# Adder layers: 36 pairs of maps a layer summed by accumulating DMAs, ring of six tiles

**Profile.** How to read it: one execution, slowest core, us unless ns; L and a number is a source line. 1 busy time by engine, 2 the same in 40 slices (tenths; PEclk the granted TensorE clock), 3 DMA queues, 4 the chain that set the end, 5 groups by cost and what they waited for, 6 DMA issues and landing times. The chain is left out here.

```text
span 3720.5 us, 56351 instructions
## 1 busy us (share of the span) xinstructions
PE 3069.2 (82%) x22760; PEld 1107.1 (30%) x22760; DVE 2943.9 (79%) x2396; ACT 2816.8 (76%) x2475; POOL 909.7 (24%) x980
## 2 busy tenths in 40 slices
PE   5777469999999999899999999985676776776666
PEld 3555322222222222322332252222222222222222
DVE  5888658999999998499999999952666656656565
ACT  4777238999999998499999999942655656656664
POOL 2000010000000000000000000003777777777775
PEclk7777679999999999999999999987787777877767
DMA  4000000000000000000000000002131231232211
GB/s 154 17 1 1 1 1 1 1 1 1 1 1 1 1 1 1 1 1 1 2 1 1 1 2 1 1 17 45 52 76 52 59 74 54 58 71 57 59 53 43
DMA packets 103999, 90.21 MB, mean 24 GB/s; under 512 B 84641, under 2 KB 85153, under 8 KB 103745
## 3 DMA queue, kind: packets, MB, share of 16 engines
q0 software_dynamic: 28672, 58.78, 5.6%
q1 hardware_dynamic: 68256, 26.63, 2.8%
q10 hardware_dynamic: 6816, 1.16, 0.2%
HBM read 66.53 MB, written 19.96 MB: 23 GB/s over the span
## 5 line engine op out<-in xcount | busy, mean ns | idle before, releaser
L1570 PE MATMUL PS<-adder_layer_Z,c_second 128*32 128x512 f32 x14144 | 1560.9, 594 | 32.6 <-DVE adder_layer_Z L1698 23.1
L1630 ACT ACTIVATE adder_layer_Z<-adder_layer_CP,AN 128x4096 f32 (+1 forms) x406 | 1480.6, 3723 | 21.1 <-PE PS L1570 21.0
L1680 DVE TENSOR_SCALAR adder_layer_Z<-adder_layer_CP,AW 128x4096 f32 (+1 forms) x478 | 1095.4, 2349 | 59.2 <-ACT adder_layer_CP L1626 58.9
L2073 POOL DMA_INDIRECT sampler_G<-neighbours,sampler_IDX x896 | 853.6, 953 | 343.5 <-issue 272.8
L1570 PEld LDWEIGHTS PS<-adder_layer_Z,c_second 128*32 128x32 f32 x14144 | 471.8, 110 | 1091.4 <-issue 930.2
L1698 DVE SCALAR_TENSOR_TENSOR adder_layer_Z<-adder_layer_CP,AW,adder_layer_Z 128x4192 f32<-128x4192 f32 x120 | 550.2, 4585 | 20.2 <-issue 20.2
L2340 ACT ACTIVATE sampler_HY<-PS,G_grids 128x512 f32<-128x512 f32 x512 | 308.9, 686 | 227.7 <-PE PS L2218 143.9
L1533 POOL MEMSET P<- 128x272 f32 x2 | 0.7, 326 | 1839.1 <-PE PS L1592 1839.1
L1630 ACT ACTIVATE P<-adder_layer_CP,AN 128x4096 f32 x84 | 312.7, 3722 | 0.0
L1570 PE MATMUL PS<-P,c_second 128*32 128x512 f32 x2368 | 283.1, 592 | 0.0
L2227 PE MATMUL PS<-sampler_HXM,G_grids 32*128 32x512 f32 x128 | 96.8, 845 | 193.2 <-DVEq L2151 192.2
(11 more groups left out here) (371 smaller groups left out, 2752.8 us busy)
## 6 DMA issues: line engine op xcount, KB each, us to landing
sampler_G<-neighbours,sampler_IDX POOLq DMA_INDIRECT x896
neighbours<-P SPq DMA_DIRECT2D x16, 578.0 KB, 6.9
neighbours<-sampler_HT SPq DMA_DIRECT2D x232, 32.0 KB, 2.0
X<-in_x SPq DMA_DIRECT2D x4, 512.0 KB, 6.6
out<-X SPq DMA_DIRECT2D x8, 256.0 KB, 3.3
c_second<-const_second SPq DMA_DIRECT2D x1, 1008.0 KB, 10.5
W<-in_w SPq DMA_DIRECT2D x1, 896.0 KB, 8.7
WB<-in_l SPq DMA_DIRECT2D x1, 864.0 KB, 4.4
```

The lines of the kernel that those rows point to most:

```text
L1570: mm = t.matmul(PS[32 * b:32 * b + 32, 2 * q + half, :], K["adder_out"][:, 32 * i:32 * i + 32], tile(slot)[:, c:c + BANK], start=start, st ...
L1630: a.activation(by_image(slot), seen(ty, tx), ACT.Relu, bias=ANf[:, weight(ty, tx, o)]).then_inc(z_act, 1)
L1680: return v.tensor_scalar(by_image(slot), seen(ty, tx), AWf[:, weight(ty, tx, o)], 0.0, ALU.subtract, ALU.max)
L2073: g.indirect_dma_start(G[th % RING][:, k, :], None, tables[b], bass.IndirectOffsetOnAxis(ap=IDX[:, b % 2, step, k:k + 1], axis=0))\
```

**Old kernel.**

- median of three runs: 3728.78 us
- the profiled execution: its own time / its span: 3722.34 us / 3720.5 us
- TensorE (PE) busy: 3069.2 us, 82%
- VectorE (DVE) busy: 2943.9 us, 79%
- ScalarE (ACT) busy: 2816.8 us, 76%
- GpSimd (POOL) busy: 909.7 us, 24%
- mean granted TensorE clock: 0.874 of full speed

**Task.**

```python
def _adder3x3(x, w):
    N, C, H, W = x.shape
    xp = jnp.pad(x, ((0, 0), (0, 0), (1, 1), (1, 1)))
    patches = jnp.stack([xp[:, :, i:i + H, j:j + W] for i in range(3) for j in range(3)], axis=2)
    patches = patches.reshape(N, C * 9, H, W).transpose(0, 2, 3, 1)
    wf = w.reshape(w.shape[0], -1)
    def per_co(wc):
        return -jnp.sum(jnp.abs(patches - wc), axis=-1)
    out = jax.lax.map(per_co, wf)
    return jnp.transpose(out, (1, 0, 2, 3))

out = _adder3x3(_conv3x3(x, conv1_w, stride=1), add1_w)
out = jax.nn.relu(_bn_train(out, bn1_g, bn1_b))
out = _adder3x3(_conv3x3(out, conv2_w, stride=1), add2_w)
out = _bn_train(out, bn2_g, bn2_b)
return jax.nn.relu(out + x)
```

**Change tried.**

`MERGED` goes from 20 to 14 a row of taps and `SLOTS` from 7 to 6. For 12 other output channels a row (36 a layer) the maps of taps 0 and 1 leave the ring: ScalarE makes one in `target` (the padded buffer P2, which was the seventh slot), VectorE the other in `other` (the network's buffer X), and a DMA issued by GpSimd adds the 2 MB of `other` to `target`; TensorE then reads `target` alone. The loop has 150 tiles and 12 sums. The contents of X are stored to DRAM at the start of the first adder layer and loaded back in the second.

```diff
--- before.py
+++ after.py
@@ -42,7 +42,8 @@
 NDENSE = TAPS - NTAP
 GK = DG * NTAP
 CHUNK = 2
-SLOTS = 7
+SLOTS = 6
+SENT = 12
@@ -51,7 +52,7 @@
-MERGED = 20
+MERGED = 14
 COST_DVE, COST_CHAIN, COST_ACT = 2.3, 4.8, 3.65
 TILE = 4 * 33 * W
 CPROWS = 4 * 33 + 2
@@ -61,6 +62,12 @@
 def merged(o):
     return o * MERGED // CH != (o + 1) * MERGED // CH
+
+
+def away():
+
+    others = [o for o in range(CH) if not merged(o)]
+    return [others[len(others) * j // SENT + 1] for j in range(SENT)]
 def shared(tiles, dve=0.0, act=0.0):
@@ -78,12 +85,32 @@
 def adder_tiles():
-    tiles = []
+    tiles, sent = [], away()
     for o in range(CH):
         for taps in ([(0, 1), (2,)] if merged(o) else [(0,), (1,), (2,)]):
-            if (o, taps[0]) not in AHEAD:
+            if (o, taps[0]) not in AHEAD and not (o in sent and taps[0] < 2):
                 tiles.append((o, taps))
-    return shared(tiles)
+    n = len(tiles)
+    at = [n * (j + 1) // SENT - 1 for j in range(SENT)]
+    made = {}
+    for j in range(SENT):
+        made.setdefault((at[j - 1] + 3) % n, []).append((sent[j], 1, "dve"))
+        made.setdefault((at[j - 1] + SLOTS + 1) % n, []).append((sent[j], 0, "act"))
+    out, dve, act = [], 0.0, 0.0
+    for r, (o, taps) in enumerate(tiles):
+        if len(taps) > 1 or dve + COST_DVE <= act + COST_ACT:
+            dve += COST_DVE + COST_CHAIN * (len(taps) - 1)
+            out.append((o, taps, "dve"))
+        else:
+            act += COST_ACT
+            out.append((o, taps, "act"))
+        for _, _, e in made.get(r, []):
+            if e == "dve":
+                dve += COST_DVE
+            else:
+                act += COST_ACT
+    return out, {at[j]: (j, sent[j]) for j in range(SENT)}, \
+        {r: [(sent.index(o), o, tx) for o, tx, _ in made[r]] for r in made}
 def late_tiles():
@@ -278,6 +305,7 @@
 def program(nc, A, C, out):
+    kept = nc.dram_tensor("kept", [128, NB * PX], F32).ap()
     tables = [nc.dram_tensor(f"neighbours{b}", [HALVES * DG * NENT, 4 * CG], F32).ap() for b in range(NB)]
     outer = ExitStack()
     with outer:
@@ -1445,7 +1473,7 @@
             def run(st, sb, sem):
                 CP = sb("CP", [128, CPROWS, WP])
-                Z = sb("Z", [128, SLOTS - 1, TILE])
+                Z = sb("Z", [128, SLOTS, TILE])
                 last = P2[:, :, :, :].rearrange("p b y x -> p (b y x)")
                 SO = XP[:, :, :, :].rearrange("p b y x -> p (b y x)")
                 padded_sum = SO[:, 0:HP * WP].rearrange("p (y x) -> p y x", x=WP)
@@ -1466,7 +1494,11 @@
                 AWf = AW[layer][:, :, :].rearrange("p t o -> p (t o)")
                 ANf = AN[layer][:, :, :].rearrange("p t o -> p (t o)")
-                tiles, late = adder_tiles(), late_tiles()
+                tiles, sums, extra = adder_tiles()
+                late = late_tiles()
+                target, other = last[:, 0:NB * PX], X[:, :]
+                t_free, o_free, t_made, o_made, gone, back, asked = (
+                    sem(n) for n in ("t_free", "o_free", "t_made", "o_made", "gone", "back", "asked"))
                 flat_late = [t for quarter in late for t in quarter]
                 early = [(o, tx, 0, "act" if q == 1 else "dve") for q, (o, tx) in enumerate(AHEAD)]
                 PER_SLOT = len(tiles) // SLOTS
@@ -1496,7 +1528,7 @@
                     return used_early(n % SLOTS) + 3 * PER_SLOT + n // SLOTS + 1
                 def tile(slot):
-                    return last[:, 0:TILE] if slot == SLOTS - 1 else Z[:, slot, :]
+                    return Z[:, slot, :]
                 def by_image(slot):
                     return tile(slot).rearrange("p (b f) -> p b f", b=NB)[:, :, 0:PX]\
@@ -1518,7 +1550,20 @@
                     y = 33 * (k // 2) + 1 + 16 * (k % 2)
                     return CP[:, y:y + 16, 1:W + 1]
+                def plane(t):
+                    return t.rearrange("p (b y x) -> p b y x", b=NB, x=W)
+
                 with nc.Block() as blk:
+                    @blk.sync
+                    def _(sp):
+                        if not layer:
+                            sp.dma_start(kept, X[:, :]).then_inc(back, 16)
+                            sp.wait_ge(back, 16)
+                        else:
+                            sp.wait_ge(gone, 16 * 3 * SENT)
+                            sp.dma_start(X[:, :], kept).then_inc(back, 16)
+                            sp.wait_ge(back, 16)
+
                     @blk.gpsimd
                     def _(g):
                         if quantiser:
@@ -1529,6 +1574,16 @@
                         g.wait_ge(c_ps, NBANK)
                         g.memset(padded_sum, 0.0)
                         g.drain().then_inc(ready, 1)
+                        with g.Fori(0, 3, 1) as ty:
+                            for j in range(SENT):
+                                g.wait_ge(t_made, ty * SENT + (j + 1))
+                                g.wait_ge(o_made, ty * SENT + (j + 1))
+                                g.sem_inc(asked, 1)
+                                g.dma_start(target.rearrange("p (a f) -> p a f", a=2),
+                                            other.rearrange("p (a f) -> p a f", a=2),
+                                            max_dma_last_dim=8192, accum_op=ALU.add).then_inc(gone, 16)
+                                g.wait_ge(gone, ty * (16 * SENT) + 16 * (j + 1))
+                                g.sem_inc(o_free, 1)
                         g.wait_ge(s_ps, NBANK)
                         g.memset(P2[:, :, 0:HP:HP - 1, :], 0.0)
                         g.memset(P2[:, :, 1:H + 1, 0:WP:WP - 1], 0.0)
@@ -1562,15 +1617,20 @@
                                               pixels(2 * b + half), start=True, stop=True, skip_group_check=True)
                         mm.then_inc(sum_ps, 1)
-                        def add_map(slot, o, start=False):
+                        t.sem_inc(t_free, 1)
+
+                        def add(z, step, o, start=False):
                             q, i = o // NI, o % NI
                             for half in range(2):
                                 for b in range(NB):
-                                    c = TILE // NB * b + BANK * half
+                                    c = step * b + BANK * half
                                     mm = t.matmul(PS[32 * b:32 * b + 32, 2 * q + half, :],
-                                                  K["adder_out"][:, 32 * i:32 * i + 32], tile(slot)[:, c:c + BANK],
+                                                  K["adder_out"][:, 32 * i:32 * i + 32], z[:, c:c + BANK],
                                                   start=start, stop=False, skip_group_check=True)
-                            mm.then_inc(z_free[slot], 1)
+                            return mm
+
+                        def add_map(slot, o, start=False):
+                            add(tile(slot), TILE // NB, o, start).then_inc(z_free[slot], 1)
                         for n, (o, tx, ty, e) in enumerate(early):
                             t.wait_ge(z_dve if e == "dve" else z_act, made_early[e][n])
@@ -1581,6 +1641,10 @@
                             for r, (o, taps, e) in enumerate(tiles):
                                 t.wait_ge(z_dve if e == "dve" else z_act, made(ty, r, e))
                                 add_map(r % SLOTS, o)
+                                if r in sums:
+                                    j, o = sums[r]
+                                    t.wait_ge(gone, ty * (16 * SENT) + 16 * (j + 1))
+                                    add(target, PX, o).then_inc(t_free, 1)
                         n = 0
                         for q, quarter in enumerate(late):
                             for o, tx, ty, e in quarter:
@@ -1644,6 +1708,11 @@
                                 if e == "act":
                                     a.wait_ge(z_free[r % SLOTS], free(ty, r))
                                     make(r % SLOTS, ty, taps[0], o)
+                                for j, o, tx in extra.get(r, []):
+                                    if tx == 0:
+                                        a.wait_ge(t_free, ty * SENT + (j + 1))
+                                        a.activation(plane(target), seen(ty, tx), ACT.Relu,
+                                                     bias=ANf[:, weight(ty, tx, o)]).then_inc(t_made, 1)
                         for n, (o, tx, ty, e) in enumerate(flat_late):
                             if e == "act":
                                 a.wait_ge(z_free[n % SLOTS], last_free(n))
@@ -1674,6 +1743,8 @@
                     def _(v):
                         if quantiser:
                             quantiser.dve(v)
+                            v.wait_ge(back, 16)
+                        v.sem_inc(o_free, 1)
                         v.wait_ge(c_sb, NBANK)
                         def make(slot, ty, tx, o):
@@ -1686,6 +1757,11 @@
                                 make(first_slot + n, ty, tx, o).then_inc(z_dve, 1)
```

(5 more changed lines are left out.)

**Effect.** Run time went up by 5.0%.

The changed kernel takes 3912.03 us (median; 3904.52 to 3922.04) against 3726.43 us for the kernel before in the same comparison: a ratio of 1.0499, 95% interval 1.0487 to 1.0511. It is 186 us slower. The profiled execution took 3904.52 us, with a span of 3902.7 us.

What follows compares the result with a forecast made beforehand. TensorE, VectorE and ScalarE together bound the adder loops. VectorE and ScalarE, the makers, save 8.5 us a pass, 51 us in six; less a quarter, about 40 us, giving 3690 us, range 3665 to 3800 us.

Steps and rivals of the forecast that it cites:

- What bounds the kernel: Adder loops: TensorE, VectorE and ScalarE bind together, each busy for about 296 of 300 us.
- The saving in work: Adder loops: VectorE and ScalarE together need 291 us a pass for 300, 2.9% less, 8.5 us a pass.
- a quarter of the saving: Taken off the 51 us saved in six passes, for the shorter ring and waits on sums, leaving about 40 us.
- the length of the DMA against its budget: Sums in the adder loops: accumulating DMA some 14 us, room about 13 us, one sum every 24 us.
- the rest of the round: After a DMA lands, VectorE's source refill and ScalarE's target map, about four tiles further on, take some 11 us together.
- just fits: Likeliest case for the DMA in the adder loops: 3690 us; 0.62 was the chance of faster by over 0.2%.
- Its line for a DMA of 16 us: Slower side, adder loops: kernel about 3900 us less what the ring absorbs; chance of slower 0.33.
- the 14 us: Accumulating DMA of 2 MB: plain transfer of 8 us, with the destination read as well some 14 us.
- the plain copy, estimated at 8 us: 2 MB moved by DMA without addition, at 355 GB/s, takes 8 us.
- the rate behind both: 355 GB/s for DMAs, from small transfers landing in 2.0 us and 864 KB in 4.4 us.
- The DMAs' traffic: Rival in the follow-ups, adder loops: DMAs' load beside the engines costs the time; no chance given.
- The store of X to DRAM and its load back: Adder layers: X's store and load lie beside other work; no size given.

**Why the prediction was wrong.**

**The main cause.** The change made the kernel 186 us slower (3912.03 us against 3726.43, ratio 1.0499) because each sum by DMA is one serial round, and that round is longer than the work it has to hide behind. The DMA adds VectorE's map into the one target tile; TensorE reads the sum; ScalarE makes its next map in the target; only then is the next DMA issued. Between the issues of two sums lie 27.0 us, the mean of the 70 rounds inside the two layers: 15.5 us for the DMA, 1.2 until TensorE comes to the sum, 2.4 for its read, 3.6 until ScalarE comes to its map, 3.7 for the map, 0.6 until the issue. The work of the two makers between two sums is 24 us. So TensorE met a late sum 43 times and stood 115.7 us before them, and the engines behind it stopped with the ring. A pass over one row of taps grew from 294 to 321 us with 12 sums in it, 26.8 us each. Three runs show it from three sides. With the additions left out, so that a DMA lands after 9.8 us, the kernel took 3758.99 us. With 9 sums a row in place of 12, each DMA as long as before, it took 3732.02 us. With two target tiles in turn and the maps placed earlier, with all 12 sums, it took 3763.91 us.

**What stays open in it.** ScalarE waited for the target to be free in only 11 of the 72 rounds, 13.2 us in all. In the others its own place in the order, seven tiles behind the last sum, held its map back. How much of the round is owed to the single target and how much to that place was not separated: the second target and the earlier places were tried together, and with one target, a ring of five and ScalarE's map one tile earlier the kernel took 3880.61 us, 31 us less.

**What bounds the kernel: right.** The prediction said that VectorE, ScalarE and TensorE bound the adder loops together. All three were busy for 296 of 300 us before. The ring of six in place of seven, put into the kernel before by itself, cost 1.7 us (3728.77 us against 3727.03, ratio at most 1.0019).

**The saving in work: there, but not in the time.** The prediction had 2.9% less makers' work, 8.5 us a pass. VectorE's busy time in a pass fell from 290 to 282 us. Yet even with 9 sums a row, where TensorE never waits for a DMA, the kernel didn't beat the one before (ratio 1.0013, interval 1.0003 to 1.0022). Its makers are busy for 286 to 289 of 300 us where they were busy for 296, and ScalarE's waits for TensorE to free slots rose from 21.0 to 69.3 us over both layers. The prediction took off a quarter of the saving for such waits; in that run they took all of it. Why the order with sums is less even than the order with merged tiles was not tried.

**The step that failed: the length of the DMA against its budget.** The prediction put the accumulating DMA at 14 us, twice the moving time of a plain copy, and its budget at 13 us (24 us between two sums, less 11 for the rest of the round), and then took "just fits" as the likeliest case. The DMA takes 15.6 us, the rest of the round 11.5, and 27 us don't fit into 24. Even the prediction's own terms are a loss: 14 and 11 are 25 us, 12 of them 300 us a pass against 294 before. Its line for a DMA of 16 us, about 3900 us less what the ring absorbs, is what came (15.6 us, 3912 us). That case had been seen, and was given a chance of 0.33.

**What the 14 us left out.** The prediction had no term for the time that GpSimd's issue takes. The issue took 1.2 to 5.6 us (median 2.4), and it ended just behind the end of a VectorE `tensor_scalar` in 69 of 72 cases. Counted from the end of the issue, the DMAs landed 12.9 us later in the median (12.5 to 14.6), with the addition left out 7.9. Here are a short and a long one of the changed kernel, the time of the issue (ns) and then the time from the issue's start to landing (us):

```profile
L1582 POOL DMA_DIRECT2D P<-X x1: 1201/1201/1201, 1134.0 to 1134.0; - x1
...
DMA to landing us min/median/max: 13.8/13.8/13.8
```

```profile
L1582 POOL DMA_DIRECT2D P<-X x1: 4506/4506/4506, 1054.3 to 1054.3; - x1
...
DMA to landing us min/median/max: 17.0/17.0/17.0
```

So 14 us is about the time of a DMA whose issue isn't held up (13.8), and most of the 1.6 us missing is the longer issue (2.4 us in the median for 1.2 at the shortest). The same holds for the plain copy, estimated at 8 us: it took 9.8 us from the start of the issue and 7.9 from its end. There was luck in the rate behind both, which came from one 864 KB load in 4.4 us; another load of the kernel before is slower for its size:

```profile
c_second<-const_second SPq DMA_DIRECT2D x1, 1008.0 KB, 10.5
```

The Trainium skill, "DMA: Bandwidth & Descriptors", section "Anatomy of one DMA — SWDGE (gpsimd) path", fits a DMA issued from GpSimd as about 2.0 us plus the bytes over 436e3. An estimate by that is 6.8 us for 2 MB. The plain copy took 9.8 us here, and the measurement decides.

**The rest of the round: right in size, not in what fills it.** The prediction had 11 us from a landing to the next issue: VectorE refills its source X, then ScalarE makes its map about four tiles further on. Measured are 11.5 us in the mean (6.5 to 18.9). But VectorE's refill never came last: GpSimd waited for ScalarE's map in the target in 1705.0 of 1757.3 us. TensorE's read of the sum, 2.4 us, had no term of its own. With VectorE's map moved four tiles later its wait for the source fell from 202.1 to 15.3 us and the kernel gained only 31 us (3881.21 us), since the wait came back as 171.3 us for ring slots.

**Rivals that fell.** The DMAs' traffic and GpSimd's work on them don't cost the time by being there: the vector and scalar instructions take the same time with the DMAs beside them (4584 against 4585 ns, 3720 against 3723, 2361 against 2349), and with two targets, where all the traffic stays (85 GB/s against 80 in the changed kernel), the kernel took 3763.91 us. The store of X to DRAM and its load back cost little: only 5 us of the 182 us between the spans lie outside the stretch of the ring's matmuls, and no computing engine waited for either transfer.

**What to carry to other kernels.**

When work is handed to a DMA inside a ring, write down the whole round of its buffer (refill, issue, landing, read) and compare it with the time between two uses; if it doesn't clearly fit, a longer spacing or a second buffer decides more than the work saved. A large wait in a profile need not be the cause: follow what the released engine waits for next, because a wait taken away at one place comes back at another while the same round runs. Where three engines stand at 98% together, a saving of 3% in work can be lost again to waits: here it was, even with sums that fit.

**What the runs showed of the hardware.**

- An addition of one SBUF tile into another by DMA, 2 MB of float32 over 128 partitions, takes 15.6 us from the start of GpSimd's issue to landing (13.7 to 18.1), 134 GB/s of source data, and 12.9 us from the end of the issue; the same transfer as a plain copy takes 9.8 and 7.9 us.
- GpSimd's issue of such a DMA took between 1.2 and 5.6 us. In 69 of 72 issues its end lies 0.1 to 0.35 us behind the end of a VectorE `tensor_scalar`; the other three, which ran beside a merged addition (`scalar_tensor_tensor`), took 1.2 us. One of the 69: issued at 1054.26 for 4.51 us it ends at 1058.77, and the pair of `tensor_scalar` below ends at 1058.46. The Trainium skill, "SBUF — State Buffer", section "SBUF: two separate sides", says that GpSimd can't write the descriptors of its DMAs while VectorE, in an operation of a 2-port performance mode, holds the ports that the two share; the timeline of the changed kernel agrees with that for this `tensor_scalar`, to 0.3 us:

```profile
1053.85 4.61 DVE L1751 TENSOR_SCALAR adder_layer_Z<-adder_layer_CP,AW 128x4096 f32 x2
1054.26 4.51 POOL L1582 DMA_DIRECT2D P<-X  x1 [25.30 <-ACT P L1714]
```

- TensorE runs more slowly just behind a long wait. Its sixteen records on a sum took 3.37 us after a wait of 4.44 us; all reads behind waits of more than 4 us took 3.0 to 3.6 us, and those without a wait 1.9 us. In the 3 us of that read the granted clock was 0.55 of full speed, near the lower of the clock's two levels (1.2 for 2.4 GHz), and the longest single record is 1062 ns against the usual 592:

```profile
1071.40:1074.40 3.00, 3.00 (x16) 0.73 (x20) 2.92 (x2) 0.33 (x1) 0.00 (x0) 0.55 0.02 5
```

Over the loops the granted clock fell from 1.00 to 0.96 or 0.97. The 72 reads took 170.4 us, some 34 us more than at 1.9 us each; how much of the 186 us that makes was not tried. With 9 sums a row, where TensorE doesn't wait for a sum, no record on a sum is longer than 593 ns:

```profile
L1627 PE MATMUL PS<-P,c_second x864: 592/592/593, 615.3 to 2440.2; 128*32 128x512 f32 x173
```
